# Where the first weights are loaded from: ScalarE's queue in place of SyncE's

**Profiler page.** The page is one execution under the profiler, slowest core; times in us unless marked ns, Lnnn a source line. Parts: engine busy times, 40 slices in busy tenths (PEclk is TensorE's granted clock), DMA queues, the critical chain, the costliest instruction groups (busy, mean ns, idle before and its releaser), DMA issues.

```text
span 284.0 us, 3740 instructions; the slowest of 8 cores (283.1 to 284.0 us)
## 1 busy us (share of the span) xinstructions
PE 276.5 (97%) x1239; PEld 227.2 (80%) x1239; DVE 208.1 (73%) x329; ACT 171.3 (60%) x213; POOL 163.3 (58%) x145
## 2 busy tenths in 40 slices
PE   7999989999999999999999999999999999999993
PEld 5787768888788888888888887888888887786893
DVE  1587899997849858985995899688664959785152
ACT  2468577877667757776775777665445798134001
POOL 6776387778965565672867475384344498431002
PEclk9999999999999999999999999999999999999999
DMA  7950400051322204120511412050001010000044
GB/s 138 311 190 0 92 21 2 3 124 9 56 69 61 56 1 104 30 57 0 132 18 40 106 27 20 0 131 3 18 1 18 1 21 0 2 0 0 1 150 148
DMA packets 15811, 15.35 MB, mean 54 GB/s; under 512 B 8112, under 2 KB 9648, under 8 KB 15792
## 3 DMA queue, kind: packets, MB, share of 16 engines
q1 hardware_dynamic: 15520, 14.85, 22.4%
q10 hardware_dynamic: 272, 0.26, 0.4%
HBM read 7.41 MB, written 2.13 MB: 34 GB/s over the span
## 4 chain that ended last, share of the span: by engine, by line
PE 92%; DVE 5%; issue 1%; POOL 0%; DVEq 0%; POOLq 0%
PE ob L858 10%; PE st L832 10%; PE ring L821 10%; PE st L839 10%; PE ob L854 10%; PE ob L855 10%; PE ring L283 4%; PE ring L284 4%; PE ring L285 4%; PE st L898 3%; DVE pl L1163 2%; DVE nmax L1235 1%; PE st L1148 1%; PE st L1155 1%; PE st L1149 1%
## 5 line engine op out<-in xcount | busy, mean ns | idle before, releaser
L546 POOL TENSOR_TENSOR pl<-pf,ph 128x512 fp32r<-128x512 f32 x64 | 86.1, 1348 | 67.4 <-ACT ph L691 66.4
L1235 DVE TENSOR_REDUCE nmax<-ring 128x1 f32<-128x512 f32 x120 | 79.9, 682 | 17.2 <-PE ring L821 15.9
L691 ACT ACTIVATE ph<-st 128x1024 fp32r<-128x1024 f32 x64 | 65.7, 1026 | 34.3 <-PE ob L858 34.1
L688 ACT ACTIVATE pf<-st 128x1024 f32<-128x1024 f32 x64 | 65.8, 1028 | 19.9 <-PE st L839 12.7
L1163 DVE TENSOR_TENSOR pl<-pf,ph 128x512 fp32r<-128x512 f32 x64 | 69.9, 1094 | 0.8 <-ACT ph L691 0.4
L858 PE MATMUL ob<-pl,v 128*128 128x512 f32 x128 | 50.6, 395 | 0.5 <-DVE pl L1163 0.5
L832 PE MATMUL st<-qa,ka 128*128 128x512 f32 x128 | 51.0, 399 | 0.0
L839 PE MATMUL st<-qb,kb 65*128 65x512 f32 x128 | 50.9, 398 | 0.0
L854 PE MATMUL ob<-ph,v 128*128 128x512 f32 x128 | 50.6, 395 | 0.0
L855 PE MATMUL ob<-ph,v 128*128 128x512 f32 x128 | 50.2, 392 | 0.0
L821 PE MATMUL ring<-ka,qa 128*128 128x512 f32 x120 | 48.9, 411 | 0.6 <-DVE nmax L1235 0.6
(11 more groups left out here) (229 smaller groups left out, 393.2 us busy)
## 6 DMA issues: line engine op xcount, KB each, us to landing
qa<-qs SPq DMA_DIRECT2D x28, 128.0 KB, 2.9
x<-x SPq DMA_DIRECT2D x8, 256.0 KB, 7.6
qb<-qs SPq DMA_DIRECT2D x14, 128.0 KB, 2.5
rbc<-bounce SPq DMA_DIRECT2D x14, 128.0 KB, 3.5
out<-x SPq DMA_DIRECT2D x7, 256.0 KB, 2.9
wo_raw<-out_w SPq DMA_DIRECT2D x4, 256.0 KB, 4.7
wo_raw<-query_w SPq DMA_DIRECT2D x1, 768.0 KB, 9.3
core_raw<-core_w SPq DMA_DIRECT2D x1, 576.0 KB, 10.8
```

The lines of the kernel that those rows point to most:

```text
L546: pool.tensor_tensor(pl[:, g % 2, cols], pf[:, g % 2, cols], ph[:, g % 2, cols].bitcast(F32), ALU.subtract).then_inc(low_pool, 1)
L688: act.activation(pf[:, g % 2, :], scores, ACT.Exp).then_inc(exp_full, 1)
L691: act.activation(ph[:, g % 2, :], scores, ACT.Exp).then_inc(exp_hi, 1)
L1235: dve.tensor_reduce(nmax2[:, t, j:j + 1], ring_bank(item), AX.X, ALU.max, negate=True).then_inc(max_read, 1)
```

**Starting point.**

| | before |
|---|---|
| time, median of 3 runs (lowest to highest) | 290.58 us (288.98 to 291.14) |
| the profiled execution's own time | 286.0 us |
| its span, slowest core (all cores) | 284.0 us (283.1 to 284.0) |
| TensorE busy | 276.5 us, 97% |
| VectorE, ScalarE, GpSimd busy | 208.1, 171.3, 163.3 us |
| chain that ended last | TensorE 92%, VectorE 5% |
| granted clock of TensorE, by core | 0.996 to 1.000 |
| data moved by the DMA engines | 15.35 MB |

**Task.**

```python
def _gn(v, G=32, eps=1e-5): ...            # (g - mean) / sqrt(var + eps), per group

def _L0_conv_ref(x, query_proj, key_proj, value_proj, out_proj):
    rx = x.reshape(B, C, -1).transpose(0, 2, 1)
    q = jnp.einsum('bnd,hkd->bnhk', rx, query_proj)
    k = jnp.einsum('bmd,dk->bmk', rx, key_proj)
    attn = jax.nn.softmax(jnp.einsum('bnhk,bmk->bnhm', q, k), axis=-1)
    v = jnp.einsum('bmd,dv->bmv', rx, value_proj)
    o = jnp.einsum('bnhm,bmv->bnhv', attn, v)
    return jnp.einsum('bnhv,dhv->bnd', o, out_proj).reshape(s)

def _L1_conv_ref(x, first_factor, core_tensor, last_factor, bias):
    weight = jnp.einsum('pqhw,op,qi->oihw', core_tensor, last_factor, first_factor)
    return conv(x, weight, padding=1) + bias[None, :, None, None]

x = x + _L0_conv_ref(_gn(x), ...)
x = x + _L1_conv_ref(_gn(x), ...)
```

**Patch.** The four loads of `kvq_raw` (128 KB each, one for each tile of channels) leave SyncE's list and are issued by ScalarE as its first instructions, ahead of its wait for the constants. The loads of `x1` stay on SyncE in the same order, now one right after another. Semaphores, tiles and sizes are the same.

```diff
-            def load_weights(c):
-                sp.dma_start(kvq_raw[:, c, :], kvq_w[:, c, :]).then_inc(kvq_loaded[c], 16)
-
             load_x(0)
             load_x(1)
-            load_weights(0)
             load_x(2)
-            load_weights(1)
             load_x(3)
-            load_weights(2)
-            load_weights(3)
             sp.dma_start(wq_raw, query_w).then_inc(wq_loaded, 16)
...
+            for c in range(CT):
+                act.dma_start(kvq_raw[:, c, :], kvq_w[:, c, :]).then_inc(kvq_loaded[c], 16)
+
             act.wait_ge(consts_ready, 3)
             act.activation(avg_var[:], neg_avg[:], ACT.Copy, scale=-float(PARTS) / N).then_inc(avg_ready, 1)
```

**Predicted.** The arrival of `x` was taken to set the pace in the first 20 us, then TensorE's fixed order, 97% busy. Tile 1's 1.4 us, nothing for tile 0 or ScalarE, gave about +1.4 us: 291.9 us, 8 in 10 between 289.3 and 294.8.

**Effect.** New time over old: 1.0211, so slower.

The kernel became slower: 295.15 us (median of 4, 292.38 to 296.39) against 289.78 us (288.66 to 291.14) for the kernel before beside it. The ratio is 1.0211, 95% interval 1.0132 to 1.0289; ratios here are of fast runs alone (executions within 1.5% of the fastest of their kernel), and so not quite the quotient of the medians. The profiled execution took 296.39 us with a span of 294.6 us, against 286.0 and 284.0 us; the mean span of the 8 cores rose from 283.6 to 290.3 us.

A forecast was written before the change was run, and what follows sets the result against it.

The forecast's parts named there:

- Direction and place: First 20 us, paced by the arrival of `x`: weights take DMA time from the pixels, kernel slower by about 1.4 us.
- Tile 0's delay goes into its slack: Start, tile 0's mean on TensorE: its later arrival is absorbed by 1.4 us between statistics' end and mean, costing nothing.
- I take 1.4 us for tile 1: Early DMA: weights compete with tiles 0 and 1; tile 1, without slack, comes 1.4 us later.
- The sum: Early DMA: 512 KB of weights takes 1.8 us at 286 GB/s or 3.8 us at 126 to 151; total about +1.4 us.
- The rival way: Early DMA: two queues raise the total, tile 1 undelayed, tiles 2 and 3 sooner, 290.0 us; no chance of its own.
- ScalarE's issues cost nothing: Start of ScalarE's list: issuing the weight loads adds 0 us, as ScalarE is idle until 7.66 us.

**Why the prediction was wrong.**

The main cause of the slowdown: with the weights asked for at once, the first tile of pixels reaches VectorE at 7.15 us instead of 4.04 us (mean of the cores). TensorE, which has 12 multiplications of ones to bridge the time, runs out of work for 2.0 to 3.2 us, and then its granted clock, as a share of the full 2.4 GHz, drops from 1.00 to 0.50 and stays there for 3 to 14 us, by core, while the first real work is done. With the weights still on ScalarE's queue and nothing changed but 24 such multiplications in place of 12, the clock stayed at 1.00 on all cores in this stage and the ratio to the kernel before went from 1.0211 to 1.0073, though the pixels were still late.

- Direction and place were right, the size wasn't: 1.4 us were forecast, and the median rose by 5.4 us. The prediction said that the weights would take DMA time from the first pixels and that nothing behind them could give the time back. Both held: the group means of the fourth and last tile of pixels, a small matmul on TensorE, came 5.6 us later on average, and the spans grew by 6.7 us.
- "Tile 0's delay goes into its slack": this step failed. The slack is the time between the end of tile 0's statistics on VectorE and the small matmul on TensorE that averages them. It was 1.4 us on the core that the prediction read, and 0.6 to 1.6 us by core; in the change tile 0's statistics ended 3.3 us late on the slowest core. The prediction had looked at tile 1 as the only one without slack and had put the whole harm there. With the weights held back until tile 0 had landed, that matmul was on time (6.63 against 6.77 us), so it was indeed tile 0 that had made it late. That kernel was no faster for it (ratio 1.0227), since now the first weights came late: TensorE waited 1.2 to 2.7 us for them.
- "I take 1.4 us for tile 1": too small, and not what was waited for. Tile 1 came 2.0 us later on the slowest core (10.50 against 8.54 us), but on no core did TensorE wait for it: on the slowest its statistics were done 1.3 us before TensorE, at the lower clock, got to them (12.59 and 13.93 us). The sum divided bytes by a rate of the kernel before, but the rate itself fell: 0.34 MB in the first 4 us against 0.54 MB. With only the first of the four weight loads on ScalarE's queue, a quarter of the bytes, tile 0 was already 2.2 us late. Why pixels and weights together move less stays open, and by core the amount moved in 4 us doesn't tell when tile 0 is there: in the change it came at 7.50 us on a core that had moved 0.47 MB and at 6.80 us on one that had moved 0.17 MB.
- The clock had no term in the sum. The kernel before shows 1.00 in each of its stretches from 4 to 10 us, with TensorE busy for 2.00 of 2.00 us in each, as multiplications of ones fill the wait for the pixels. A prediction that lets tile 0 come later has to ask what TensorE does once these are used up. On the slowest core the first tile's mean came 2.0 us late after the wait, and the lower clock added 4.2 us by the third tile's, 6.2 us by the end of this stage.
- The rival way, two queues that move more than one and a kernel no slower, didn't come: less was moved in the first 4 us, and with only the second half of tile 0 moved to ScalarE's queue, both queues carrying pixels, 0.55 MB were moved against 0.54 MB over one. The Trainium skill, page "DMA: Bandwidth & Descriptors", section "Issuing engines are not separate DMA queues", says that what either engine starts runs on the same 16 DMA engines, and that only issue time is saved. These two amounts agree with it.
- "ScalarE's issues cost nothing" held. They took 1.85 us from 0.79 us on, and ScalarE's next work for the pixels came at 9.89 us.
- With the weights put first on SyncE's own queue, without ScalarE, the kernel lost 2.5%. So the second queue isn't needed for the harm; bytes that come ahead of tile 0 on the same queue do it as well.

**What to carry to other kernels.**

When a change moves a transfer, ask for each consumer what it does until the data come, and whether the filler that keeps TensorE busy is long enough for the new time. A gap of 2.3 us at the start went with a loss of 6.0 us on one core, since it took the clock with it, and gaps of 2.0 to 2.3 us on three cores of the change, where the clock came back after some 3 us, with 3.1 to 3.7 us by the fourth tile's mean. And the order of loads on one queue was worth keeping here: asked for beside the pixels the weights made the first pixels late, and asked for after them they were late themselves.

**What the runs showed of the hardware beyond that.**

- The length of an idle stretch doesn't settle whether the clock falls. With one weight load beside the pixels, core 5 stood 1.18 us and stayed at 1.00, and core 6 stood 1.10 us and was at 0.50 from 12 to 16 us. How long it stays down varies as well: in the change, the fourth tile's mean came on TensorE at 19.1 to 19.6 us on three cores and at 22.1 to 24.0 us on the other five, with the first tile's within 0.8 us of each other.
- The kernel before seems to have such falls too, now and then; the clocks by core say so, and no trace of such an execution was kept. In one of its executions beside these runs (288.85 us) core 7 had a span of 286.9 us at a clock of 0.992, and the others 282.7 to 284.4 us at 0.999 to 1.000. That may be much of why its own times range from 285.8 us upwards.
- The DMA engines of all cores move little for a while, early on. In the kernel before the mean of the cores was 377 GB/s in the slice from 3.0 to 3.25 us and 64 GB/s in that from 4.25 to 4.5 us, and it stayed under 140 GB/s until 6.0 us; tile 0's 0.52 MB was through just ahead of this. In the change it was at 104 GB/s from 5.25 to 5.75 us. If what isn't through before this hollow has to wait for its end, a small loss of rate can make tile 0 very late, as it was; that is an argument and was not tested. What makes the hollow was not tried.
